# A fused attention and ternary feed-forward block: work redistributed between engines and over the schedule

## What was changed

- The 512 tokens of x of block 0 are loaded once, as f32 in two halves on the SyncE queue at the very start, into the buffer of the residual. VectorE casts them to bf16 for the projections. Before, GpSimd's queue loaded them with a cast, and the residual's copy was loaded again at slot 8.
- The threshold of W1 moves from slot 16 to 19 and that of W2 from 43 to 46; the planned slots of the quantization's loads, and of the side work, move too. For W2 the clipping goes from GpSimd to VectorE.
- LayerNorm 1: the squares go from VectorE to ScalarE; VectorE forms each normalized chunk with one product straight into bf16, and the f32 copy is scaled by another operation, on GpSimd for blocks 1 to 3, on VectorE for block 0. The centering of block 0 goes from GpSimd to VectorE.
- In slots that have a square root TensorE takes four filling items ahead of the last scores, where it took two.
- In the last LayerNorm 2 GpSimd centers all eight chunks as soon as the mean is there, and VectorE multiplies all eight; before, each engine did both steps for four chunks.
- The list of slots grows by one; `f2` of block 0 begins at slot 51, `f1` of block 1 at 70 and the late list at 93, each one slot later.

```diff
...
@@ -81,8 +81,9 @@
...
-COST = {"gamma": 1.25, "cast1": 0.95, "rstd1": 3.4, "norm1": 1.25}
-ROOM = (3.8, 3.8, 1.3)
+COST = {"gamma": 1.25, "cast1": 0.5, "center": 0.8, "rstd1": 3.4, "norm1": 0.8, "scale1": 0.8, "clip": 0.8}
+ROOM = (2.6, 3.8, 1.3)
+EARLY = ("norm1",)
...
@@ -93,17 +94,17 @@
...
-    fill[16].append(("gam", 0, 0))
+    fill[19].append(("gam", 0, 0))
...
-    spread(fill, 34, 2, f1_items(0))
-    fill[43].append(("gam", 1, 0))
+    spread(fill, 34, 1.85, f1_items(0))
+    fill[46].append(("gam", 1, 0))
     first = f2_items(0, 0, 1)
...
-    spread(fill, 50, 2.2, first)
-    spread(fill, 69, 3.3,
+    spread(fill, 51, 2.25, first)
+    spread(fill, 70, 3.3,
            f1_items(1)[:6] + [("st2", 0, 0), ("st2", 0, 1)] + f1_items(1)[6:]
            + f2_items(1, 0, 1) + wo_items(2) + f2_items(1, 1, 4)
            + [("st1", 2, 0), ("st1", 2, 1)] + f2_items(1, 4, 8))
...
-    spread(fill, 92, 4, late)
+    spread(fill, 93, 4, late)
...
-    sqrt_at = {}
+    sqrt_at, square_at = {}, {}
     for k in range(NBLK):
         c = where[("wo", k, DCH - 1)]
-        pack(c, [("cast1", k, dc) for dc in range(DCH)], 1.0, 5.0)
-        c = where[("st1", k, 1)] + 1
-        sqrt_at[c] = SQRT_OF[("st1", k)]
-        pack(c, [("rstd1", k, 0)], 1.0, 3.5)
-        pack(c + 1, [("norm1", k, dc) for dc in range(DCH)], 1.0, 4.0)
+        pack(c, [("cast1", k, dc) for dc in range(DCH)], 4.0)
+        square_at[c + 1] = k
+        c = where[("st1", k, 1)]
+        if k == 0:
+            pack(c, [("center", k, dc) for dc in range(DCH)], 4.0)
+        sqrt_at[c + 1] = SQRT_OF[("st1", k)]
+        pack(c + 1, [("rstd1", k, 0)], 4.0)
+        pack(c + 2, [("norm1", k, dc) for dc in range(DCH)], 2.2)
+        assert all(("norm1", k, dc) not in aux[n] for dc in range(DCH)
+                   for n in range(where[("f1", k, 0)], NSLOT))
+        if k == 0:
+            pack(where[("f1", k, 0)], [("scale1", k, dc) for dc in range(DCH)])
         c = where[("st2", k, 1)] + (1 if k < 3 else 0)
         sqrt_at[c] = SQRT_OF[("st2", k)]
         aux[c + (1 if k < 3 else 0)].append(("rstd2", k, 0))
     pack(2, [("gamma", i, 0) for i in range(32)])
-    aux[16].append(("thr", 0, 0))
-    for n, i in enumerate(range(32, 46)):
-        pack(18 + n, [("gamma", i, 0)])
-    pack(33, [("gamma", i, 0) for i in range(46, NPASS)])
-    assert max(c for c in range(NSLOT) if ("gamma", 31, 0) in aux[c]) < 16
-    assert max(c for c in range(NSLOT) if ("gamma", 63, 0) in aux[c]) < 43
-    aux[43].append(("thr", 1, 0))
...
+    aux[19].append(("thr", 0, 0))
+    for n, i in enumerate(range(32, NPASS)):
+        pack(20 + n * 4 // 5, [("gamma", i, 0)], 1.3)
+    assert all(("gamma", 31, 0) not in aux[c] for c in range(19, NSLOT))
+    assert all(("gamma", 63, 0) not in aux[c] for c in range(46, NSLOT))
+    aux[46].append(("thr", 1, 0))
+    for n, i in enumerate(range(32, NPASS)):
+        pack(47 + n // 2, [("clip", i, 0)], 0.5)
...
-QUANT_AT = ([15 + n * 2 // 3 for n in range(32)] + [43 + n * 2 // 3 for n in range(32)])
+QUANT_AT = ([20 + n * 5 // 6 for n in range(32)] + [47 + n * 3 // 5 for n in range(32)])
...
@@ -218,15 +227,14 @@
...
             key = max(key, QUANT_AT[(0 if kind == "f1" else 32) + 2 * t + 1] + 1)
...
-    loads.append((8, "x", 0, 0))
...
@@ -357,12 +365,15 @@
...
-                    sync.wait_ge(sem["q1red"], 28)
+                    sync.wait_ge(sem["q1red"], 30)
...
+            for h in range(2):
+                c = slice(h * 2048, (h + 1) * 2048)
+                sync.dma_start(x2a[:, c], xP[2][:, c]).then_inc(sem[f"xf{h}"], 16)
...
@@ -379,13 +390,13 @@
...
-            for dc in range(4, DCH):
-                sync.wait_ge(sem["ln2v"], dc - 3)
+            for dc in range(DCH):
+                sync.wait_ge(sem["ln2v"], dc + 1)
...
@@ -406,7 +417,6 @@
...
-            xb_load(2)
...
@@ -415,16 +425,20 @@
...
-                gpsimd.wait_ge(sem["q1red"], 20 + hc)
+                gpsimd.wait_ge(sem["q1red"], 25 + hc)
...
                     gpsimd.wait_ge(sem["thr"], w + 1)
-                gpsimd.wait_ge(sem[f"qld{i % 3}"], 16 * (i // 3 + 1))
                 q = qld[i % 3][:, :]
-                chain(gpsimd.tensor_scalar(q, q, lim[:, w:w + 1], nlim[:, w:w + 1], ALU.min, ALU.max))
+                if i < 32:
+                    gpsimd.wait_ge(sem[f"qld{i % 3}"], 16 * (i // 3 + 1))
+                    chain(gpsimd.tensor_scalar(q, q, lim[:, w:w + 1], nlim[:, w:w + 1],
+                                               ALU.min, ALU.max))
+                else:
+                    gpsimd.wait_ge(sem["qclip"], i - 31)
...
@@ -442,32 +456,45 @@
...
+            def ln1_scale(k):
+                xk = x2[k % 2]
+                for dc in range(DCH):
+                    c = slice(dc * 512, (dc + 1) * 512)
+                    gpsimd.wait_ge(sem["x2b"], DCH * k + dc + 1)
+                    gpsimd.tensor_tensor(xk[:, c], xk[:, c], rstd1[:, :], ALU.mult
+                                         ).then_inc(sem["xn"], 1)
...
                 xk = x2[k % 2]
...
-                if i == 23:
-                    ln1_center(0)
             ln1_center(1)
+            ln1_scale(1)
             ln2_out(0)
...
+            ln1_scale(2)
             ln2_out(1)
...
+            ln1_scale(3)
             ln2_out(2)
-            ln2_out(3)
+            ln2_center(3)
...
@@ -483,7 +510,8 @@
...
-                tensor.wait_ge(sem[f"xb{buf}"], count)
+                if cb != 2:
+                    tensor.wait_ge(sem[f"xb{buf}"], count)
...
@@ -518,6 +546,8 @@
...
                 for dc in range(DCH):
+                    if cb == 2 and ch == 0:
+                        tensor.wait_ge(sem["xcast"], dc + 1)
...
@@ -542,7 +572,10 @@
...
-                s = sem["cast1" if kind == "st1" else "cast2"]
+                if kind == "st1":
+                    s = sem["cast1" if which == 0 else "sq1"]
+                else:
+                    s = sem["cast2"]
...
@@ -667,13 +700,14 @@
...
-                for it in FILL[c][:2]:
+                cut = 4 if c in SQRT_AT else 2
+                for it in FILL[c][:cut]:
...
-                for it in FILL[c][2:]:
+                for it in FILL[c][cut:]:
...
@@ -684,6 +718,12 @@
...
+            def squares(k):
+                for dc in range(DCH):
+                    scalar.wait_ge(sem["cast1"], DCH * k + dc + 1)
+                    scalar.activation(sq1[:, dc * 512:(dc + 1) * 512], QT_r[:, k, dc, :], AF.Square
+                                      ).then_inc(sem["sq1"], 1)
...
@@ -760,9 +802,22 @@
...
-                chain(vector.tensor_copy(QT_r[:, k, dc, :], xk[:, c]))
-                vector.tensor_tensor(sq1[:, c], QT_r[:, k, dc, :], QT_r[:, k, dc, :], ALU.mult
-                                     ).then_inc(sem["cast1"], 1)
+                vector.tensor_copy(QT_r[:, k, dc, :], xk[:, c]).then_inc(sem["cast1"], 1)
...
+            def clip(i):
+                vector.wait_ge(sem[f"qld{i % 3}"], 16 * (i // 3 + 1))
+                vector.tensor_scalar(qld[i % 3][:, :], qld[i % 3][:, :], lim[:, 1:2], nlim[:, 1:2],
+                                     ALU.min, ALU.max).then_inc(sem["qclip"], 1)
...
+            def center(k, dc):
...
+                vector.tensor_tensor(x2[k % 2][:, c], x2[k % 2][:, c], mean1[:, :], ALU.subtract
+                                     ).then_inc(sem["xc"], 1)
...
+            def scale1(k, dc):
...
+                vector.tensor_tensor(x2[k % 2][:, c], x2[k % 2][:, c], rstd1[:, :], ALU.mult
+                                     ).then_inc(sem["xn"], 1)
...
@@ -774,6 +829,8 @@
...
+                if k >= 1:
+                    vector.wait_ge(sem["xn"], DCH * k)
...
@@ -782,8 +839,8 @@
...
-                chain(vector.tensor_tensor(xk[:, c], xk[:, c], rstd1[:, :], ALU.mult))
-                vector.tensor_copy(QT_r[:, k, dc, :], xk[:, c]).then_inc(sem["x2b"], 1)
+                vector.tensor_tensor(QT_r[:, k, dc, :], xk[:, c], rstd1[:, :], ALU.mult
+                                     ).then_inc(sem["x2b"], 1)
...
@@ -792,9 +849,9 @@
...
-                for dc in range(4, DCH):
+                for dc in range(DCH):
                     c = slice(dc * 512, (dc + 1) * 512)
-                    chain(vector.tensor_tensor(xk[:, c], xk[:, c], mean2[:, :], ALU.subtract))
+                    vector.wait_ge(sem["xc2"], dc + 1)
...
@@ -814,8 +871,8 @@
...
-                    if j == 0:
-                        vector.wait_ge(sem[f"xl{k % 2}"], 16 * (k // 2 + 1))
+                    if j == 0 and k >= 1:
+                        vector.wait_ge(sem[f"xl{k % 2}"], 16 * ((k + 1) // 2))
...
@@ -830,6 +887,7 @@
...
+                    vector.wait_ge(sem["xn"], DCH * k + dc + 1)
...
 
...
+            for dc in range(DCH):
+                vector.wait_ge(sem[f"xf{dc // 4}"], 16)
+                vector.tensor_copy(xb[0][:, dc * 512:(dc + 1) * 512],
+                                   x2a[:, dc * 512:(dc + 1) * 512]).then_inc(sem["xcast"], 1)
...
@@ -880,6 +948,9 @@
...
```

(59 more changed lines are left out.)

## The program it belongs to

```python
# x: (4, 4096, 1024); 16 heads, 4 kv heads of 64; window 1024
q, k, v = x @ Wq.T, x @ Wk.T, x @ Wv.T
scores = 30.0 * tanh((q k^T / 8) / 30.0)          # causal, window of 1024
o = softmax(scores) v
x = layernorm(x + o @ Wo.T)
gamma = mean(abs(W))                              # of W1 (4096x1024), of W2 (1024x4096)
Wq = clip(round(W / (gamma + 1e-5)), -1, 1)
h = relu(x @ Wq1.T + b1)
x = layernorm(x + h @ Wq2.T + b2)
```

## Where the time went without the edit

| | value |
|---|---|
| median of 3 runs | 1109.84 us (1109.21 to 1117.05) |
| profiled execution | 1112.63 us, span 1111.1 us |
| spans of the 8 cores | 1102.0 to 1111.1 us |
| busy: PE, DVE, ACT, POOL | 929.0, 514.2, 608.2, 383.1 us |
| PE busy in 0 to 30 us | 9.82 us |
| PE busy in 100 to 350 us | 184.87 us of 250 |
| PE busy in 900 to 1060 us | 157.82 us of 160 |
| PE busy in 1060 to 1111 us | 19.59 us of 51 |
| GpSimd subtraction, 128x512 f32 | 1267 ns in the mean |
| GpSimd quantization, its three operations | 1194, 1157, 1082 ns for 128x1024 |
| ScalarE relu, 128x512 | 685 ns |

### Its profile

The page is one execution under the profiler, slowest core; times in us unless marked ns, Lnnn a source line. Parts: engine busy times, 40 slices in busy tenths (PEclk is TensorE's granted clock), DMA queues, the critical chain, the costliest instruction groups (busy, mean ns, idle before and its releaser), DMA issues.

```text
span 1111.1 us, 14743 instructions; the slowest of 8 cores (1102.0 to 1111.1 us)
## 1 busy us (share of the span) xinstructions
PE 929.0 (84%) x4746; PEld 380.8 (34%) x4836; DVE 514.2 (46%) x609; ACT 608.2 (55%) x456; POOL 383.1 (34%) x373
## 2 busy tenths in 40 slices
PE   2899768666859999698879898997989989999980
PEld 1434324222313333233323333332334434444430
DVE  0277555426678744146484222445434144631234
ACT  0699659837739998487867776665672100011000
POOL 1000107878880078878810160003002503024004
PEclk9999889878869999799989999998999999999995
DMA  9969987789569476776501133311111452224201
GB/s 145 204 159 244 250 198 176 199 252 256 146 133 284 119 189 180 189 180 167 125 23 49 39 123 114 95 39 39 38 57 48 152 162 75 79 66 140 76 19 76
DMA packets 55081, 147.44 MB, mean 133 GB/s; under 512 B 6624, under 2 KB 14816, under 8 KB 52960
## 3 DMA queue, kind: packets, MB, share of 16 engines
q1 hardware_dynamic: 43344, 119.22, 36.7%
q0 software_dynamic: 11664, 27.27, 13.0%
HBM read 141.22 MB, written 18.87 MB: 144 GB/s over the span
## 4 chain that ended last, share of the span: by engine, by line
PE 49%; DMA 16%; POOL 12%; DVE 10%; issue 7%; ACT 5%; POOLq 0%; DVEq 0%; SPq 0%; ACTq 0%
PE gps L576 17%; PE gps L562 13%; DMA qin<-w1P 6%; PE pvO L642 4%; PE spsP L616 4%; PE pvD L648 3%; DMA xb<-xP 3%; PE gps L534 3%; POOL qout L431 3%; POOL qld L427 2%; POOL qld L428 2%; DMA w1q<-qout 2%; PE gps L551 2%; ACT Pst L710 2%; ACT Tst L696 2%
## 5 line engine op out<-in xcount | busy, mean ns | idle before, releaser
L696 ACT ACTIVATE Tst<-spsP 128x1024 f32<-128x1024 f32 x288 | 281.3, 1023 | 169.8 <-PE spsP L616 87.1
L710 ACT ACTIVATE Pst<-Tst,cm 128x3072 bf16<-128x3072 f32 x96 | 274.0, 2854 | 13.0 <-PE pvD L648 0.9
L576 PE MATMUL gps<-hT,ring 128*128 128x512 bf16 x999 | 232.5, 388 | 17.0 <-DMA ring<-w2q 9.8
L562 PE MATMUL gps<-QT,ring 128*128 128x512 bf16 x1000 | 231.3, 385 | 14.3 <-DVE QT L815 6.5
L576 PEld LDWEIGHTS gps<-hT,ring 128*128 128x128 fp8e4 x1024 | 98.6, 99 | 147.0 <-issue 39.6
L562 PEld LDWEIGHTS gps<-QT,ring 128*128 128x128 fp8e4 x1024 | 97.5, 98 | 144.2 <-issue 36.1
L616 PE MATMUL spsP<-QT,KT 64*128 64x512 bf16 x576 | 103.6, 392 | 36.4 <-ACT Tst L696 33.7
L642 PE MATMUL pvO<-Pst,Vv 128*64 128x512 bf16 x576 | 119.9, 408 | 15.8 <-DVE QT L733 15.4
L827 DVE TENSOR_SCALAR hT<-gps,b_sb 128x512 bf16<-128x512 f32 x76 | 56.3, 747 | 163.0 <-PE gps L562 162.6
L648 PE MATMUL pvD<-Pst,vrep 128*64 128x512 bf16 x576 | 118.2, 402 | 0.0
L685 ACT ACTIVATE hT<-gps,b_sb 128x512 bf16<-128x512 f32 x52 | 35.6, 685 | 134.2 <-PE gps L562 134.2
(11 more groups left out here) (72 smaller groups left out, 739.8 us busy)
## 6 DMA issues: line engine op xcount, KB each, us to landing
qin<-w1P SPq DMA_DIRECT2D x32, 512.0 KB, 11.7
qin<-w2P SPq DMA_DIRECT2D x32, 512.0 KB, 6.4
qld<-w1P SPq DMA_DIRECT2D x32, 512.0 KB, 5.3
ring<-w1q SPq DMA_DIRECT2D x64, 256.0 KB, 2.7
qld<-w2P SPq DMA_DIRECT2D x32, 512.0 KB, 4.8
ring<-w2q SPq DMA_DIRECT2D x64, 256.0 KB, 2.8
ring<-wob SPq DMA_DIRECT2D x32, 256.0 KB, 6.3
xb<-xP POOLq DMA_DIRECT2D x6, 1024.0 KB, 22.0
```

The source lines that it names most:

```text
L562: mm = tensor.matmul(out[:, :], weight(tile, (fc % 2) * 8 + dc), QT_r[:, k, dc, :], start=(dc == 0), stop=(dc == DCH - 1))
L576: mm = tensor.matmul(out[:, :], weight(tile, fc % 16), hT[:, fc * 512:(fc + 1) * 512], start=(fc == 0), stop=(fc == NFC - 1))
L696: scalar.activation(Tst[:, (T % 3) * 1024:(T % 3 + 1) * 1024], spsP[T % 2][:, :], AF.Tanh, scale=1.0 / 240.0).then_inc(sem["tanh"], 1)
L710: scalar.activation(Pst[c % 2][:, :], Tst[:, :], AF.Exp, bias=cm30[:, :], scale=30.0).then_inc(sem["expd"], 1)
```

## Expected

The prediction took TensorE to bound the kernel, with its waiting time as what could be won. Its terms, -8 -14 -7 -3 +6 = -26 us, gave 1084 us, with a range from 1068 to 1101 us.

## Measured

Run time went down by 4.5%.

The changed kernel takes 1061.61 us (median of 4 runs, 1061.06 to 1064.19) against 1111.05 us for the kernel before on the same chip. The ratio is 0.9551, with a 95% interval from 0.951 to 0.9591: it is faster by about 49 us. The profiled execution has a span of 1060.3 us, against 1111.1 us.

What follows compares the result with a forecast made beforehand.

Steps and rivals of the forecast that it cites:

- three places named: Where TensorE's waits could be won: tail 8 us, Wo tiles 14 us with block 0's normalized chunks 7 us, start 3 us.
- the Wo tiles should come in time: 14 us: Around 230 to 258 us: 1.2 quantization loads per slot instead of 1.5 end most of TensorE's 18.0 us wait, winning 14 us.
- the tail at 8 us: Last LayerNorm 2: GpSimd centers from the mean on, VectorE's products run behind it, and the kernel ends about 8 us earlier.
- LayerNorm 1 of block 0, forecast 7 us: First feed-forward product of block 0: one product per chunk and centering off GpSimd take 7 us from waits of 6.5 + 5.2 us.
- 3 us against for squares on ScalarE: LayerNorm 1: 32 squares on ScalarE, about 0.69 us each and mostly in its idle time, cost 3 us.
- the danger that the prediction named for its other side: ScalarE stalls behind VectorE's casts in each LayerNorm 1, and later thresholds delay quantized W2: near 1115 us; slower, chance 0.06.
- The other half of that danger: Thresholds three slots later hold up the quantized W2, costing TensorE more than the queue's relief gives.
- should give 3 us: Start, where TensorE waits 20.2 us: x on a second queue beside Wq, and 2 MB less in the next stage, win 3 us.
- 2 MB less: Stage after the start: 2 MB less in it, counted within the start's 3 us gain.
- The late list, forecast 3 us against: The late list starts a slot later and depends on a store and a load of block 3's x, costing 3 us.

## Review

### Why the prediction was right on the direction and wrong on the size

**The outcome.** Forecast were 1084 us with a range from 1068 to 1101 us; it was 1061.6 us, 49 us faster and not 26. The direction held, and so did two of the three places named: the tail and the stage of the Wo tiles with LayerNorm 1 behind it. At the third, the start, it went the other way. The sum was too small: two terms were mis-sized by much, and one stage had none.

**The main cause.** The loads of W1 for the quantization are planned later and at a slower pace in the list of the SyncE queue (1.2 per slot instead of 1.5). A load of that kind waits in the queue until GpSimd has a buffer free, and all that stand behind it wait too, the tiles of Wo among them. Counted in the sorted list, the first Wo tile stood behind 15 such loads before and behind 7 after (9 with the old pace and the later start); it was issued at 223.8 us and at 203.9 us, and TensorE's waits of 18.0 us for these tiles are gone. With the old pace put back alone (and the loads begun one slot earlier) the changed kernel took 1085.2 us, 22 us more. With the slower pace put alone into the kernel before (the loads begun one slot later, and one call of GpSimd's centering moved to suit) it took 1100.3 us against 1114.5 us of the kernel before in the same comparison, ratio 0.9868, 15 us less. So 15 to 22 of the 49 us are shown to come from it.

**Step that failed: "the Wo tiles should come in time: 14 us".** The mechanism was right and the term too small. Slots can be told apart in a trace by ScalarE's exp, one per slot of attention. The four slots from the 26th to the 30th exp, with the Wo items of block 0 in them, took 49.5 us before and 26.7 us after, 22.8 us less. The forecast took TensorE's wait of 18.0 us less a remainder of 4 us. No remainder was left: TensorE had no idle time at all in these slots after the change. And it left out the clock. In the kernel before the granted clock was at the lower level, 1.2 GHz, from about 214 us on, after TensorE had been idle for most of 211 to 214 us; it stayed there through the wait, was back at 2.4 GHz by 238 us, when TensorE was at work again, and fell once more at the second wait. About the same matmuls kept TensorE busy for 31.0 us before and for 26.7 us after, so the clock was worth 4.3 us. The 22 us that the old pace cost in the changed kernel have another part, which isn't in these 22.8 us: beside the new plan the old pace also delays the pieces of W2 that VectorE reduces, from the same queue. VectorE waited 13.5 us for them between 255 and 380 us (7.6 us in the changed kernel, 1.2 us over the whole span in the kernel before), and TensorE 8.1 us for a normalization of attention behind one of these waits.

**Step that failed: the tail at 8 us.** It was 13.0 us in the two traces (32.4 us from the start of the mean to the end before, 19.4 us after), and 14.4 us when the old tail alone was put back into the changed kernel. Centering from the mean on was priced well: GpSimd was done 11.3 us after it began, and the last product was ready 15.7 us after the start of the mean, where the forecast, 1094 to 1095 us with the mean at 1078.7 us, was 15 to 16 us. Before, the last product was ready 23.7 us after it, so this part gave the 8 us of the forecast. The prediction had nothing for what follows the last product: 8.7 us to the end of the span where GpSimd issued the last store, 3.7 us where SyncE did. That is the missing 5 us.

**LayerNorm 1 of block 0, forecast 7 us, with 3 us against for squares on ScalarE.** The stage from the 30th to the 36th exp became 14.6 us shorter: the waits for the normalized chunks fell from 11.7 to 2.0 us, and TensorE was busy for 41.0 us instead of 45.6 us, with a granted clock of 0.93 instead of 0.79. With the old arithmetic of LayerNorm 1 put back alone that stage took 6 to 10 us longer. But the kernel took 1064.5 us, only 1.6 us more than the changed one, within the uncertainty, where the forecast netted 4 us. It is given back from the 36th to the 45th exp, where VectorE now scales block 0's f32 copy (4.8 us), and from the 57th to the 62nd (5.8 us). There the danger that the prediction named for its other side is real, though small: ScalarE sat 7.1 us for VectorE's casts of block 1 and then spent 4.3 us on the squares, with the next tanh behind them. (Its longest wait for such casts, 27.0 us, came at block 3, when attention was over and it had no tanh to do.) The other half of that danger, quantized W2 that comes too late, didn't come true: TensorE's waits for those tiles fell from 9.8 to 4.2 us.

**What the clipping on VectorE may cost.** VectorE takes its work in order too, and it now clips W2 ahead of the casts of block 1: from 433 to 482 us it waited 16.6 us for the loads of W2, 37.8 us in 18 waits over the span. From the 57th to the 62nd exp the changed kernel needs 48.9 us where the kernel before needs 33.1 us. A part of that is work that moved there (190 matmuls on record against 171). The prediction has no term for the clipping, and it wasn't tried alone, so its price stays open.

**Step that failed: "should give 3 us" at the start.** The first matmul came at 28.6 us instead of 20.2 us, 8.4 us later. TensorE waits for the mask before anything else, and the mask, 256 KB, now stands behind 2 MB of x on its queue and landed 25.8 us after its issue. The prediction looked at the bytes of x and Wq alone. With mask and identity loaded first the first matmul came at 17.4 us. It cost little at the end: that kernel was only 2.7 us faster, within the uncertainty.

**Step that failed: no term for the stage of the reductions.** From the 13th to the 17th exp the changed kernel needs 27.4 us instead of 42.1 us, and gives back 5.7 us by the 21st, where the threshold of W1 now stands: 9 us net, for which the prediction had only "2 MB less". VectorE waited 21.8 us for pieces of W1 in that stage before and 4.0 us after. With the second load of x put back that stage took 29.9 us, so the load isn't what made it long. The thinner placement of the reductions and the later threshold are left as causes; they weren't tried alone.

**The late list, forecast 3 us against.** From the 96th exp to the last mean it took 253.8 us instead of 238.6 us. Of that, 10.9 us is TensorE's busy time, work of earlier slots that moved there, and 4.3 us more idle time, near the forecast.

**The account.** Undone one by one, the pace gives back 22 us, the tail 14 us, the second load of x 4 us and the arithmetic of LayerNorm 1 2 us, 43 of the 49 us by the unrounded figures; the last two are not clear of the uncertainty. Such parts need not add up: the pace alone on the kernel before gave 15 us. Not tried alone were the later thresholds, the thinner reductions, the clipping and the centering of block 0 on VectorE, the four filling items ahead of the last scores, and the one slot by which the lists move.

### What to carry to other kernels

A load that is issued too early into an in-order queue and then waits for its buffer holds up the urgent ones behind it, here the Wo tiles by 20 us: look at what the queue itself waits for, and at which urgent loads stand behind. Price a wait of TensorE by the length of the whole stretch against a stretch of the same work without the wait, not by the wait alone: here 18.0 us of waits came with 4.3 us of matmuls at the lower clock. When a large load is moved to the head of a queue, list the small ones behind it and who waits for them. When work is moved to an engine that takes it in order, look at what it waits for there and at what stands behind. At the end of a kernel count from the last store's issue to the end of the span, for the engine that issues it.

### What the runs showed of the hardware

- The end behind the last store was longer where GpSimd issued it: 8.2 us and 8.1 us from the start of the issue (two kernels), against 3.6 us with SyncE (in the changed kernel, and with mask and identity loaded first), each store 256 KB. The last store itself landed 2.3 to 2.5 us after its issue in all four, so the difference lies behind the landing; what makes it the runs don't take apart.
- A VectorE operation with two inputs in SBUF slows beside GpSimd's: the eight products of the changed tail took between 0.68 and 1.74 us each, the long ones while GpSimd was centering, and GpSimd's subtractions took 1.70 us then, where its first took 1.25 us. By the Trainium skill, page "SBUF — State Buffer", section "SBUF: two separate sides", the two engines share a pair of ports as an exclusive lock, so that the one that comes second waits for the whole instruction of the other. The durations agree with that: 1.74 us is about one product of 0.68 us and most of one centering of 1.25 us.
- Small loads behind a large one on the same queue landed late: the identity (32 KB) and the mask (256 KB) took 1.8 and 4.0 us from issue to landing at the head of the SyncE queue, and 19.6 and 25.8 us behind the two halves of x.
- A square of 128x512 bf16 on ScalarE takes 0.61 us in the trace. Eight back to back took 4.27 us, 0.53 us each.
